# C rows of a selective scan by broadcast transfers from HBM instead of TensorE's spread, in the mixed expert stages

### Which function is being tuned?

```python
xn = _layernorm(x)
x = x + _L0_attn_ref(xn, ...) + _L0_ffn_ref(xn, ...)
xn = _layernorm(x)
x = x + _L1_attn_ref(xn, ...) + _L1_ffn_ref(xn, ...)

# _L0_ffn_ref: every expert on every token, weighted by its score
for e in range(8):
    a, g = split(x @ w1[e].T)                # 352 columns each
    out += where(expert_ids == e, silu(a) * g @ w2[e].T, 0)

# _L1_attn_ref, per batch row: 256 channels, 16 states
dbc = u @ W_x                                # dt (64), B (16), C (16)
delta = clip(softplus(dt @ W_dt + b_dt), 0.001, 0.1)
dA = exp(delta[..., None] * A)
dBu = delta[..., None] * u[..., None] * B[:, :, None, :]
h_t = dA_t * h_{t-1} + dBu_t
y_t = sum_n h_t[d, n] * C_t[n]
out = ((y + u * D) * silu(res)) @ W_out
```

### What was edited?

`b_d` in HBM takes the 16 C rows beside the 16 B rows. Four new tiles `cs` in SBUF hold C rows, each written by a broadcast transfer; in the mixed stages (`b1` is not the last batch row) VectorE's product reads the C row from there instead of PSUM bank 4, and the 26 spread matmuls of a mixed stage are gone. The late steps in T and the tail keep the spread. The 36 transfers that build the attention's stacked rows, issued ahead of the B rows so far, are now issued in pairs behind each B and C row. The DMA scratch size is set to 4096.

```diff
-    b_d = nc.dram_tensor("b_d", [NST, N], F32, kind="Internal").ap()
+    b_d = nc.dram_tensor("b_d", [2 * NST, N], F32, kind="Internal").ap()
...
+        cs = [sb(f"cs{i}", [P, HALF]) for i in range(RING)]
...
+            def load_c(b1, t):
+
+                tb, n_ = divmod(t, NST)
+                if t >= RING:
+                    sp.wait_ge(S["hc_r"], nth("hc_r", 2 * (b1 * 2 * NST + t - RING) + 1))
+                    settle(sp)
+                sp.dma_start(cs[t % RING][:, :], b_d[NST + n_:NST + n_ + 1, tb * HALF:(tb + 1) * HALF].broadcast_to([P, HALF]))\
+                    .then_inc(S["c_in"][t % RING], 16)
...
-                sp.dma_start(b_d, bc[0:NST, :]).then_inc(S["b_out"], 16)
+                sp.dma_start(b_d, bc[0:2 * NST, :]).then_inc(S["b_out"], 16)
...
+                if not (isinstance(b1, int) and b1 == B - 1):
+                    for t in range(RING):
+                        load_c(b1, t)
...
-                    for s in range(2):
-                        for a in range(2):
-                            stack(a, s)
+                    if b1 is None:
+                        for d in range(36):
+                            stack_row(d)
                 if b1 is not None:
                     for t in range(RING, EARLY):
                         load_b(b1, t, bs[t % RING][:, :])
+                        load_c(b1, t)
+                        for d in range(2 * (t - RING), min(36, 2 * (t - RING) + 2)):
+                            stack_row(d)
...
                     up(b0, 3 * e, 1)
-                    if len(ts) > 0:
-                        spread_c(b1, ts[0], bank(4))
                     up(b0, 3 * e + 3, 0)
...
                     up(b0, 3 * e + 1, 1)
-                    if len(ts) > 1:
-                        spread_c(b1, ts[1], bank(4))
                     up(b0, 3 * e + 2, 1)
...
-                dve.wait_ge(S["cc_p"], t + 1)
+                if isinstance(b1, int) and b1 == B - 1:
+                    dve.wait_ge(S["cc_p"], spread(b1, t_))
+                    c_row = bank(4)
+                else:
+                    dve.wait_ge(S["c_in"][t_ % RING], 16 * (b1 * len(range(t_ % RING, EARLY, RING)) + t_ // RING + 1))
+                    c_row = cs[t_ % RING][:, :]
                 dve.wait_ge(S["y_r"], nth("y_r", 2 * (t - 2) + g))
-                dve.tensor_tensor(hc[g][n_ % 2][:, :], hs[g][n_ % 2][:, :], bank(4), ALU.mult).then_inc(S["hc_r"], 1)
+                dve.tensor_tensor(hc[g][n_ % 2][:, :], hs[g][n_ % 2][:, :], c_row, ALU.mult).then_inc(S["hc_r"], 1)
...
-    nc = bacc.Bacc("TRN2", target_bir_lowering=False, num_devices=1)
+    nc = bacc.Bacc("TRN2", target_bir_lowering=False, num_devices=1, dynamic_dma_scratch_size=4096)
```

More of the change, by code:

```diff
@@ L180, in program @@
         S["b_in"] = [sem(f"b_in{i}") for i in range(RING)]
+        S["c_in"] = [sem(f"c_in{i}") for i in range(RING)]
         block = ctx.enter_context(nc.Block())
@@ L310, in steps, with spread @@
             return range(-(-e * EARLY // (2 * EXPERTS)), -(-(e + 1) * EARLY // (2 * EXPERTS)))
+        def spread(b1, t):
+            if isinstance(b1, int) and b1 == B - 1:
+                return b1 * (2 * NST - EARLY) + t + 1
+            return b1 * (2 * NST - EARLY) + t - EARLY + 1
         def product_made(w, n_, g):
@@ L391, in stack, with stack_row @@
             def stack(a, s):
[L393 to L398, removed]
+                for d in range(9):
+                    stack_row(s * 18 + a * 9 + d)
+            def stack_row(d):
+                s, d = divmod(d, 18)
+                a, d = divmod(d, 9)
+                j, r = divmod(d, 3)
+                src = parts_d[a, j, s * HPS * DH:(s + 1) * HPS * DH, :].rearrange("(h c) t -> c h t", c=DH)
+                row = ((j * 3 + r) if a == 0 else (r * 3 + j)) * DH
+                dst = qs[s % 2][row:row + DH, :, :] if a == 0 else ks[s % 2][row:row + DH, :, BAND:BAND + N]
+                sp.dma_start(dst, src).then_inc(S["stack_in"], 16)
             def load_b(b1, t, dst):
@@ L1746, in times_c @@
                     return
+                t_ = t
                 tb, n_ = divmod(t, NST)
@@ L1871, in late_times_c @@
                     dve.wait_ge(S["h_s"], nth("h_s", 2 * t + g))
-                    dve.wait_ge(S["cc_p"], t + 1)
+                    dve.wait_ge(S["cc_p"], spread(b1, EARLY + k))
                     dve.wait_ge(S["y_r"], nth("y_r", 2 * (t - 2) + g))
```

### What does the profiler show before the change?

One profiled execution on the slowest core, in us unless ns is written; L12 is line 12 of the kernel. 1 busy time (PEld: TensorE's weight loads), 2 busy tenths in 40 slices (PEclk: granted clock), 3 DMA queues, 4 the chain that ended last, 5 costly groups with the idle time before them and its releaser, 6 DMA issues.

```text
span 1487.1 us, 26914 instructions
## 1 busy us (share of the span) xinstructions
PE 1295.5 (87%) x9132; PEld 780.9 (53%) x9132; DVE 1126.6 (76%) x1975; ACT 756.0 (51%) x1164; POOL 689.7 (46%) x564
## 2 busy tenths in 40 slices
PE   5999987997999989998999888995999988886667
PEld 4566664734555566734555466733555566633334
DVE  5433545667999787768999687765899887749998
ACT  3422152566776254567775264466687253544333
POOL 2400000017998153327997154315899344316784
PEclk9999999999999999999999999998999999998889
DMA  7020011024110121024110122025110013011111
GB/s 209 23 65 1 15 36 36 2 72 107 50 47 19 31 53 47 16 79 108 50 44 14 33 48 51 16 73 99 49 44 30 15 37 64 16 31 64 57 57 36
DMA packets 54513, 72.28 MB, mean 49 GB/s; under 512 B 8052, under 2 KB 25356, under 8 KB 54324
## 3 DMA queue, kind: packets, MB, share of 16 engines
q1 hardware_dynamic: 52720, 69.63, 17.7%
q10 hardware_dynamic: 1652, 0.88, 0.3%
HBM read 61.36 MB, written 9.04 MB: 47 GB/s over the span
## 4 chain that ended last, share of the span: by engine, by line
PE 65%; DVE 15%; issue 10%; ACT 5%; DMA 2%; POOL 2%; DVEq 0%; SPq 0%; ACTq 0%; POOLq 0%
PE ps L1128 17%; PE ps L1280 10%; PE ps L1142 4%; PE ps L1438 4%; PE ps L1422 4%; PE ps L1424 3%; PE ps L1317 2%; PE ps L1322 2%; DVE negmax L1815 2%; DVE x_in L1741 2%; PE ps L1471 2%; PE ps L1150 2%; DVE hc L1752 2%; PE ps L1493 2%; DVE x L1776 2%
## 5 line engine op out<-in xcount | busy, mean ns | idle before, releaser
L1128 PE MATMUL ps<-xnT,w1T 128*128 128x512 f32 (+1 forms) x768 | 376.0, 611 | 18.2 <-ACT sa L791 11.8
L587 POOL TENSOR_TENSOR dBu<-du,bs 128x512 f32<-128x512 f32 x220 | 282.6, 1293 | 49.7 <-DMA bs<-b_d 24.4
L1280 PEld LDWEIGHTS ps<-w2T,hT 128*128 128x128 f32 (+1 forms) x1536 | 192.5, 195 | 92.2 <-issue 61.8
L1280 PE MATMUL ps<-w2T,hT 128*128 128x128 f32 (+1 forms) x1536 | 197.9, 280 | 23.6 <-DVE x L1776 22.5
L897 ACT ACTIVATE ps<-delta,A_s 128x512 f32<-128x512 f32 x220 | 150.2, 689 | 115.5 <-DVE x_in L1741 89.6
L1765 DVE TENSOR_TENSOR hT<-sa,ps 128x512 f32<-128x512 f32 (+1 forms) x192 | 130.4, 679 | 99.3 <-PE ps L1128 78.2
L1128 PEld LDWEIGHTS ps<-xnT,w1T 128*128 128x128 f32 (+1 forms) x768 | 130.0, 185 | 143.5 <-issue 103.7
L791 ACT ACTIVATE sa<-ps 128x512 f32<-128x512 f32 (+1 forms) x192 | 110.2, 594 | 156.7 <-PE ps L1128 156.0
L943 ACT ACTIVATE pt<-ps 128x1024 f32<-128x1024 f32 x128 | 129.9, 1021 | 88.7 <-PE ps L1424 88.7
L1815 DVE TENSOR_REDUCE negmax<-ps 128x4 f32<-128x768 f32 x128 | 120.0, 956 | 36.4 <-PE ps L1322 35.7
L577 POOL TENSOR_TENSOR y<-y,hc 128x512 f32<-128x512 f32 x96 | 121.8, 1269 | 28.8 <-DVE hc L1752 28.1
(11 more groups left out here) (304 smaller groups left out, 2338.1 us busy)
## 6 DMA issues: line engine op xcount, KB each, us to landing
bs<-b_d SPq DMA_DIRECT2D x110, 256.0 KB, 3.2
qs<-parts_d SPq DMA_DIRECT2D x144, 64.0 KB
ks<-parts_d SPq DMA_DIRECT2D x144, 64.0 KB
parts_d<-part SPq DMA_DIRECT2D x8, 768.0 KB, 3.6
hb<-b_d SPq DMA_DIRECT2D x12, 256.0 KB, 3.6
x_in<-in_L_attn_x SPq DMA_DIRECT2D x4, 512.0 KB, 4.9
att<-b_d SPq DMA_DIRECT2D x6, 256.0 KB, 4.4
out<-x SPq DMA_DIRECT2D x3, 512.0 KB, 3.2
```

What stands on the lines that cost most here:

```text
L587: pool.tensor_tensor(dBu[g][n_ % 2][:, :] if t < last(b0) else late_product(n_, g), du[:, g, tb * HALF:(tb + 1) * HALF], bs[n_ % RING][:, ...
L1128: pe.matmul(bank((2, 6)[k % 2] if gate else k % 2)[0:m, :], w1T[:, k // 3, gate * F + f0:gate * F + f0 + m], xnT[:, BAND + tb * HALF:BAND ...
L1280: t = pe.matmul(out_bank(tb, e)[:, s * P:(s + 1) * P], hT[e % 2][0:m, c, s * P:(s + 1) * P], w2T[0:m, e, c, :], start=(c == 0), stop=(c == 2))
```

### What were the times without the change?

| | before |
|---|---|
| measured, median of 3 (us) | 1497.9 |
| the profiled execution's own time (us) | 1488.87 |
| its span in the profile (us) | 1487.1 |
| TensorE busy (us) | 1295.5 (87%) |
| VectorE busy (us) | 1126.6 (76%) |
| GpSimd busy (us) | 689.7 (46%) |
| ScalarE busy (us) | 756.0 (51%) |
| share of the chain that ended last: TensorE, VectorE, GpSimd | 65%, 15%, 2% |

### What happened to the run time?

Change in run time: +2.8%.

The changed kernel took 1535.88 us (median of 4 runs, 1532.26 to 1544.06) against 1497.41 us, a ratio of 1.0275 with an interval of 1.0195 to 1.0356: 38 us slower. The profiled execution took 1534.29 us, with a span of 1532.5; the engines' busy times in it were TensorE 1300.1 us, VectorE 1193.4 (66.8 more), GpSimd 742.8 (53.1 more), ScalarE 757.3.

A forecast was written before the change was run, and what follows sets the result against it. The prediction took TensorE, VectorE and GpSimd as all nearly full in the mixed stages. Mutual waits would add 0.8 us to each of 78 steps, 62 us, giving 1560 us, range 1525 to 1592; slower by over 0.5% had 0.88.

The forecast's parts named there:

- The mutual wait: Mixed stages: VectorE's product on two SBUF operands and GpSimd's operations each wait for the other's whole operation.
- Its price: Mixed stages: GpSimd 6.3 and VectorE 6.2 us a step against 5.3; 0.8 us taken over 78 steps, 62 us.
- the late B row: Start of mixed stages: no term for it; queue has room, parts behind the B rows wanted only next stage.
- The spreads on TensorE: Mixed stages: removing 78 matmuls of 0.38 us, 10 us a stage, gives back little alone, at most 30 us.
- The rival forecast of 1470 us: Products meet gaps between GpSimd's operations, TensorE sets the step, removed spreads return whole; faster by over 0.5% had 0.08.
- no engine has room to spare: Mixed stages: in a 40 us stretch TensorE is busy 36.95 us, VectorE 37.69 and GpSimd 36.58.

### Why was the prediction right, and where it was not?

**What the time is made of.** The main cause is one operand. In the mixed stages, where the experts run beside 26 steps of the scan, VectorE's product of h with the C row read the C row from PSUM, and in the change reads it from SBUF, where its other operand is. Such an operation and GpSimd's operations wait for each other. With that operand alone put back into PSUM, and all transfers, waits and moved parts of the change kept (C's values are left out of those steps), the kernel took 1473.9 us against 1535.88 us: the operand costs 62 us. That run was also 25 us under the kernel before (1498.7), so the rest of the change gives 25 us. The 38 us that were measured are the one less the other.

**The mutual wait: right.** It was read from a few lines of the trace of before: a product of VectorE on two SBUF tiles took 1.01 us beside GpSimd and 0.69 us without it, and GpSimd's operations were stretched too. In the changed kernel the product with C has a median of 1.17 us in its second group of channels, where it was 0.68. One line shows it: a product that began at 463.30 inside a GpSimd operation that ends at 464.00 ended at 464.55, and GpSimd's next operation took 1.72 us in place of 1.27. The page "SBUF — State Buffer" of the Trainium skill (section "Who interferes with whom") says that a VectorE instruction with two SBUF inputs contends with a GpSimd instruction that reads SBUF, and one with at most one SBUF input, outside VectorE's two-port modes, does not. The trace agrees on both: VectorE's `hT` products, with one operand in PSUM, kept 0.67 us in the same stretch.

**Its price: right in sum, by other parts, and so in part by luck.** Forecast was 0.8 us a step, 62 us. In each mixed stage VectorE was busy 159.8 us with the SBUF operand and 137.5 without, 22.3 us over 26 steps, 0.86 us a step. The forecast took two waits of 0.6 us a step and took off a share, not worked out, for waits that fall into idle time. Measured, a product was lengthened by 0.43 us in the mean (22.3 us over 52), since the first of the two in a step often meets no contest (median 0.72 us), and against the kernel with the operand back in PSUM none of it fell into idle time: the three stages grew by 66.6 us and VectorE's busy time in them by 67.0. The forecast lengthened GpSimd by 1.2 us a step, to 6.3 us, and made it the slower of the two; measured, it was lengthened by 0.67 us a step (17.5 us a stage). The stages followed VectorE, which idles about 13 us a stage in both kernels. Against the kernel before, the stages grew by only 41.3 us, 0.53 us a step, because 25 us of VectorE's idle time went at the same time; the late B row, below, is the source.

**The spreads on TensorE: right.** It was said that one of three nearly full engines would give back little. It gave back nothing that can be measured: with the 78 spread matmuls beside the C transfers the kernel took 1471.35 us, and without them 1473.9. The rival forecast of 1470 us, in which the products find gaps between GpSimd's operations and the removed spreads come back whole, names a time that was reached in a run, but not for that reason.

**The late B row: the step that failed.** The forecast of 1560 us lay 24 us above the measured time. The prediction said of the parts' transfers only that they were wanted in the next stage and that the queue has room, and gave their move no term. It said that no engine has room to spare, read from 40 us late in a stage; over a whole mixed stage of the kernel before, VectorE idles 21.4 us of 159. The missing term was on the page before: GpSimd's products idled 24.4 us for B rows, in three waits. In the first mixed stage the fifth B row stood in SyncE's queue behind 36 transfers of parts, and GpSimd waited 6.21 us for it. In the changed kernel it idles 0.3 us for B rows. With only the 36 transfers of parts moved, the kernel before went from 1503.06 to 1479.94 us, 23 us. That 62 less 25 makes the measured 38 is bookkeeping and no second proof, as both terms are taken against the same run; the 23 us are the independent sign.

The order of the parts is not the only way to lose the wait. With the parts put back ahead of the fifth B row, the changed kernel took 1539.92 us, 1.0234 of the kernel before where the changed kernel has 1.0275, and GpSimd idled 0.5 us for B rows. There the fifth row landed 6.8 us after its issue, against 10.3 in the kernel before.

**The rivals that fell.** That the C transfers or their waits hold back the scan: with them and the spreads together the kernel is 27 us faster than before (1471.35 against 1498.7). That TensorE's lower granted clock (0.91 to 0.93 in the changed kernel's mixed stages, 0.95 to 0.97 before) cost the time: without the spreads and with the operand in PSUM it was granted 0.98 to 0.99, and with all the spreads and an SBUF operand 0.93 to 0.94. Nor did the lower clock add to the time: VectorE's idle time in the three stages is 39.2 us in the changed kernel and 39.5 with the operand in PSUM.

**What stays open.** The operand cost 62 us in the changed kernel, and 44.5 us when it alone was changed in the kernel before (a tile of ones in SBUF read in place of the C row, 1543.21 against 1498.7). In that run GpSimd still waited 27.6 us for B rows in three waits, and VectorE's idle time was 17.8 us a stage, against 21.4 before and 13.0 in the changed kernel. So part of the cost went into slack beside those waits; which slack was not isolated. The 37 us between the changed kernel with its parts ahead and the kernel before (1539.92 against 1503.06) are not a third price of the operand, as the B row's wait is gone there too. Why the rows landed sooner in it stays open. The slower scan is not why the wait went: with the operand alone changed, GpSimd was ready for the fifth row as late in the stage (22.1 us after its first product in both) and still waited 7.09 us.

### What carries over to other kernels?

Before an operand of VectorE is moved from PSUM to SBUF, count the operations that then read two SBUF tiles and look at what GpSimd does beside them: here 156 such products next to a GpSimd that was busy for 83% of a mixed stage (131.5 of 159 us) cost 62 us, and the 78 matmuls whose removal this bought had been free. A change with several parts is priced part by part: an order of transfers alone was worth 23 us in the kernel before, and the row of idle time that showed it was on the page before. The same order was worth nothing that could be measured in the changed kernel, whose late row landed sooner, so each part is measured in the kernel in which it will stand, and its wait is read again there. A slower engine is an easy reason for a wait that is gone; the times of issue, of readiness and of landing, counted from the same mark, tell whether it is the right one.

### What did the runs show of the hardware that was not expected?

A GpSimd operation can be held up by a product that starts after it. In the changed kernel these two lines stand side by side:

```profile
457.69 2.17 POOL L616 TENSOR_TENSOR dBu<-du,bs 128x512 f32<-128x512 f32 x1
```

```profile
458.07 0.66 DVE L1783 TENSOR_TENSOR hc<-x_in,cs 128x512 f32<-128x512 f32 x1
```

VectorE's product began 0.38 us later and took its plain 0.66 us; GpSimd's took 0.90 us more than 1.27. The page "SBUF — State Buffer" of the Trainium skill (section "SBUF: two separate sides") says that whichever starts first has the ports for the whole instruction. By the starts in the trace the second one had them here, so the start of a GpSimd record need not be the moment from which it holds them.

The transfers of the parts also ran at two rates. In 8 us in which little but they were on their way (334 to 342 in the kernel before) the DMA engines moved 87 GB/s, and in the kernel with the SBUF operand alone (341 to 350) 90; in the changed kernel with the parts ahead (341 to 350) it was 166, although the 36 transfers are the same. A B row took up to 19.0 us from issue to landing in the first, 20.6 in the second and at most 8.2 in the third. The third differs from the first two in that B and C rows share a table of twice the size, and that eight rows, not four, are loaded ahead. Neither was tried alone. The smaller DMA scratch is not the reason, as the second has it too.
